# A query tile's matmuls spread over one attention step fewer

**Profiler page.** How to read it: one execution, slowest core, us unless ns; L and a number is a source line. 1 busy time by engine, 2 the same in 40 slices (tenths; PEclk the granted TensorE clock), 3 DMA queues, 4 the chain that set the end, 5 groups by cost and what they waited for, 6 DMA issues and landing times.

```text
span 3636.0 us, 48539 instructions; the slowest of 8 cores (3567.5 to 3636.0 us)
## 1 busy us (share of the span) xinstructions
PE 3489.9 (96%) x18304; PEld 1723.1 (47%) x18304; DVE 1314.4 (36%) x1431; ACT 1137.9 (31%) x1365; POOL 263.9 (7%) x392
## 2 busy tenths in 40 slices
PE   3999999999999999999998999999999999999995
PEld 2444444444444444444443344565555555544463
DVE  3132213222047888788778300360000000012225
ACT  2122212221157777777777200130000000000003
POOL 1000000000001111111111101010000000000000
PEclk9999999999999999999999999999999999999997
DMA  7932213232522232223222455587444554455436
GB/s 175 189 143 87 89 64 122 89 101 97 169 61 47 44 62 50 44 53 65 47 45 53 89 93 102 97 161 128 92 82 82 93 93 82 81 111 99 90 72 220
DMA packets 126126, 342.25 MB, mean 94 GB/s; under 512 B 44080, under 2 KB 73392, under 8 KB 102576
## 3 DMA queue, kind: packets, MB, share of 16 engines
q0 software_dynamic: 39744, 191.91, 29.4%
q1 hardware_dynamic: 86128, 146.96, 12.2%
HBM read 484.57 MB, written 46.14 MB: 146 GB/s over the span
## 4 chain that ended last, share of the span: by engine, by line
PE 89%; ACT 4%; issue 3%; DVE 2%; DMA 2%; POOL 0%; SPq 0%; ACTq 0%; DVEq 0%; POOLq 0%
PE pp L645 21%; PE pp L417 12%; PE pp L404 11%; PE pp L556 10%; PE pp L474 9%; PE pp L657 9%; PE pp L524 3%; PE pp L526 3%; PE pp L509 3%; PE pp L507 3%; ACT pex L795 2%; PE pp L388 2%; PE pp L429 2%; DVE acc L970 1%; DMA yout<-oqr 1%
## 5 line engine op out<-in xcount | busy, mean ns | idle before, releaser
L645 PE MATMUL pp<-attn,slabs 128*128 128x512 bf16 (+1 forms) x4096 | 777.6, 353 | 3.8 <-DMA slabs<-wgd 3.8
L795 ACT ACTIVATE pex<-pp,bsb 128x1024 bf16<-128x1024 f32 (+1 forms) x632 | 678.9, 1085 | 190.2 <-PE pp L509 140.2
L970 DVE TENSOR_TENSOR acc<-acc,pex 128x1024 f32<-128x1024 f32 x488 | 601.4, 1232 | 102.5 <-ACT pex L795 70.0
L645 PEld LDWEIGHTS pp<-attn,slabs 128*128 128x128 bf16 x4096 | 400.9, 98 | 376.6 <-issue 5.5
L474 PE MATMUL pp<-xto,wq 128*128 128x384 bf16 (+1 forms) x2048 | 485.6, 352 | 17.0 <-ACT q L770 16.9
L417 PE MATMUL pp<-xnt,wk 128*128 128x512 bf16 x2048 | 447.9, 379 | 0.0
L404 PE MATMUL pp<-wv,xnt 128*128 128x512 bf16 x1792 | 400.5, 379 | 0.0
L556 PE MATMUL pp<-ring,attn 128*128 128x512 bf16 (+1 forms) x2016 | 391.1, 355 | 1.0 <-ACT ytm L814 1.0
L657 PE MATMUL pp<-ring,x 128*128 128x512 bf16 (+1 forms) x2016 | 387.5, 355 | 0.0
L474 PEld LDWEIGHTS pp<-xto,wq 128*128 128x128 bf16 x2048 | 196.8, 98 | 244.1 <-issue 41.2
L417 PEld LDWEIGHTS pp<-xnt,wk 128*128 128x128 bf16 x2048 | 199.3, 98 | 235.0
(11 more groups left out here) (66 smaller groups left out, 1915.1 us busy)
## 6 DMA issues: line engine op xcount, KB each, us to landing
xs<-xb SPq DMA_DIRECT2D x64, 1024.0 KB, 7.0
slabs<-wgd POOLq DMA_DIRECT2D x64, 1024.0 KB, 10.1
wq<-wqd POOLq DMA_DIRECT2D x32, 1024.0 KB, 7.8
ring<-wdd POOLq DMA_DIRECT2D x64, 512.0 KB, 6.3
ring<-w3d POOLq DMA_DIRECT2D x64, 512.0 KB, 6.2
yout<-oqr SPq DMA_DIRECT2D x24, 416.0 KB, 4.9
wv<-wvd POOLq DMA_DIRECT2D x16, 512.0 KB, 28.9
wk<-wkd POOLq DMA_DIRECT2D x8, 1024.0 KB, 66.1
```

The costliest lines, as they stand in the source:

```text
L645: mm = t.matmul(pp[:, bank, 0:w], M.slabs[:, slab, i, :], attn[:, i, tok], start=(i == 0), stop=(i == IC - 1))
L795: s.activation(M.pex[:, n % R.npex, 0:w], src[:, 0:w], AF.Exp, bias=bsb[:, SHIFT_COL:SHIFT_COL + 1]).then_inc(s_exp, 1)
L970: v.tensor_tensor(both, both, ex.rearrange("p (a c) -> p a c", a=2), ALU.add).then_inc(s_add, 1)
```

**Old kernel.**

- time, median of 3: 3638.24 us (3638.23 to 3639.19)
- profiled execution, its own time: 3638.03 us
- its span on the slowest core (core 7): 3636.0 us
- TensorE (PE) busy: 3489.9 us, 96%
- VectorE (DVE) busy: 1314.4 us, 36%
- ScalarE (ACT) busy: 1137.9 us, 31%
- chain that ended last: PE 89%, ACT 4%, issue 3%, DVE 2%, DMA 2%
- query matmuls (L474) on core 7: 2048, first at 1006.9 us, last at 1975.6 us
- query matmuls (L474) on core 0: 3072, first at 634.8 us, last at 1501.6 us

**Computes.**

```python
qkv = layernorm(x) @ w_qkv.T                       # q: 32 heads, k and v: 8 heads
scores = einsum('bskgd,btkd->bkgst', qh, kh) / sqrt(128)
probs = softmax(where(causal, scores, min))
attn = einsum('bkgst,btkd->bskgd', probs, vh).reshape(B, S, 4096)
x = x + layernorm(attn @ w_dense.T)
x12 = layernorm(x) @ w12.T + b12
x1, x2 = split(x12, 2)
x = x + layernorm((silu(x1) * x2) @ w3.T + b3)
```

**Change tried.** The matmuls of a tile are handed out over `hi - lo - 1` steps instead of `hi - lo`; the count is cut off at 32, and where the interval has one step nothing changes. In step `hi`, the last of the tile, no query matmul is left.

```diff
         lo, hi = self.qdone[j - 1], self.qdone[j]
-        return j * IC + (IC * (n - lo)) // (hi - lo)
+        return j * IC + min(IC, (IC * (n - lo)) // max(1, hi - lo - 1))
```

**Estimate beforehand.** Attention was taken as bound by TensorE, with query matmuls filling ScalarE's time. Core 0's 3616.6 us plus 92 turns at 1.30 us (120, less about 8) gave about 3728, with 2 us to time 3729; likeliest 3728, range 3695 to 3742.

**After the run.** Change in run time: +2.1%.

The changed kernel takes 3714.46 us (median; 3712.32 to 3715.06 us), the kernel before 3638.23 us: a ratio of 1.0207, 95% interval 1.0187 to 1.0227. It is slower by 76 us. The prediction was 3728 us in a range of 3695 to 3742. (Ratios and ranges here leave out executions in which one die ran at a lower clock; medians are over all.)

The account below looks back on a forecast made before the run.

Parts of the forecast that it names:

- The chain at the turn: Tile turn: next step's exponential, then eviction, then next tile's first matmul; ScalarE's order fixes it, finishing sooner doesn't move the eviction.
- That the slowest core would change: Core 0 goes from 3616.6 to about 3728 us, core 7 ends near 3671; cores 0 and 4 become slowest.
- some 35 were given: Core 7, 3.2 matmuls a step: loses 0.6 us in each of 60 turns, some 35 us.
- The price of a turn: Core 0's tile turns: 1.30 us becomes idle at each of 92, 120 us, with about 8 us taken off.
- just cover: Core 0's turn: 8 matmuls (1.30 us) plus weigh and scores (0.90 us) just cover the exponential and eviction chain.
- 8 us off: Core 0: about 8 us off the 120 for turns with a short exponential, a sum in between, or fewer fillers.
- The way to no loss that was named: Eviction released by the tile's last matmul, not the exponential: core 7's waits vanish, 3638 - 17 = 3621 us.

**Why the prediction was right, and which term was too large.**

**The main cause.** The change is slower because it takes the query matmuls out of the step in which TensorE needs them as cover. At each turn from one query tile to the next, the next tile writes the same PSUM bank and has to wait for ScalarE's eviction, and ScalarE's program puts that eviction behind one more exponential. On core 0, from the kernel before to the changed one, the recorded waits before query matmuls rose from 9.5 us in 22 times to 97.5 us in 90 times, and the stretch from the first to the last query matmul from 866.8 to 963.1 us. Two runs tie the loss to this place: with portions as large but the empty step put first in the tile the kernel took 3630.85 us, and with the change as it is but the eviction ahead of that exponential 3623.87 us, both without such a wait on core 0, against 3714.46 us for the change.

**The chain at the turn: right for the changed kernel.** The prediction said that the eviction would not move ahead of the exponential however soon the tile ends. In one turn of the changed kernel, on core 0, it starts at 703.38 us, 1.01 us after the exponential's start, though the recorded end of the tile's last matmul is 701.29 us. In the Trainium skill, "PSUM — Partial Sum Buffer", section "Engine vs sequencer instructions", ScalarE's queue is called strict FIFO; the trace agrees: at all but the first of the 92 turns of that core the eviction starts 0.10 us before the recorded end of the exponential ahead of it, and never earlier.

**That the slowest core would change: right.** Cores with nine blocks have 92 turns with 8 matmuls each in the step that was emptied, those with seven about 60 with 3 or 4. Core 0 was given 3728 and came to 3709.8 us, core 7 was given 3671 and came to 3662.6; its stretch of query matmuls grew from 968.7 to 999.4 us, by 30.7, where some 35 were given. With the change on the seven-block cores alone, the nine-block cores stayed at 3617.7 and 3614.7 us and the kernel took 3671.22 us.

**The price of a turn: too large.** The step that missed is that the 8 matmuls of the last step "just cover" the chain of exponential and eviction on core 0, so that all of their 1.30 us becomes new idle time, 112 us in all after 8 us off. The stretch of core 0 grew by 96.3 us, 1.05 us for each of 92 turns. With the eviction moved ahead of the exponential in the changed kernel, no turn waits and the stretch lasts 849.1 us. Measured from there, the changed kernel idles 114.0 us at its turns, close to the 112, but the kernel before had already idled 17.7 us, which the prediction put at nothing on core 0. That the 112 came so close is in part luck, as it holds for the mean and not for the turns: most of them idle between 0.5 and 1.9 us. (The sum itself, 3616.6 + 112 + 2, gives 3731 us and not 3729; nothing hangs on it.)

The prediction also took the chain as fixed at every turn. But in the kernel before, the eviction hung at most turns on the tile's own last matmul. One turn of its core 0, together with the scores ahead of it:

```profile
1002.04 0.38 PE L509 MATMUL pp<-q,ksl 128*128 128x512 bf16 x1
1002.25 1.46 PE L474 MATMUL pp<-xto,wq 128*128 128x384 bf16 x8
1002.62 1.11 ACT L795 ACTIVATE pex<-pp,bsb 128x1024 bf16<-128x1024 f32 x1 [1.05 <-PE pp L509]
...
1003.81 0.49 ACT L770 ACTIVATE q<-pp 128x384 bf16<-128x384 f32 x1
```

The 8 matmuls end at 1003.71 and the eviction starts at 1003.81, 1.19 us after the exponential's start; without them it is 1.01 us. Of the 92 evictions ahead of a turn in the kernel before, 67 start 0.09 to 0.15 us behind the recorded end of the tile's last matmul. That it is the matmul that releases them is read from this distance; in the changed kernel with the eviction moved ahead of the exponential, where the trace names the matmul as releaser, it is 0.10 us too. From the scores to the next tile's first matmul it was 2.41 us (1002.04 to 1004.45) and is 2.22 us (701.78 to 704.00). So a turn like this loses 1.30 - 0.19 = 1.11 us.

Other turns lose more or less than that. Take as idle at a turn what lies beyond the usual distance from one matmul to the next (0.22 us behind one of 512 columns, 0.16 behind one of 384). In 22 turns of core 0 ScalarE also has a reciprocal to make just ahead of the exponential. There the eviction starts 0.10 us before the recorded end of the exponential in the kernel before too, so the chain was fixed as the prediction had it, and the idle time rose from 13.2 to 41.6 us, 1.29 us each. These are also the 22 turns with a recorded wait in the kernel before. In the other 70 it rose from 4.0 to 70.5 us, only 0.95 us each. A turn with a reciprocal in the changed kernel:

```profile
1000.21 0.60 ACT L781 ACTIVATE rec<-pp 128x512 f32<-128x512 f32 x1 [1.48 <-PE pp L536]
...
1000.90 0.63 ACT L783 ACTIVATE rec<-rec 128x512 f32<-128x512 f32 x1
...
1001.43 1.10 ACT L795 ACTIVATE pex<-pp,bsb 128x1024 bf16<-128x1024 f32 x1
...
1002.43 0.48 ACT L770 ACTIVATE q<-pp 128x384 bf16<-128x384 f32 x1
...
1003.06 1.78 PE L474 MATMUL pp<-xto,wq 128*128 128x384 bf16 x10 [1.70 <-ACT q L770]
```

**The way to no loss that was named: it exists, but the change hadn't taken it.** The prediction gave 3621 us for an eviction released by the tile's last matmul. The change together with an eviction ahead of that exponential took 3623.87 us, and there the trace names the tile's last matmul as the eviction's releaser. With the old spread the same edit to ScalarE's order took 3645.79 us, as TensorE then waits for exponentials that stand behind the eviction (24.1 us against 7.1 on core 0).

**What stays open.** Whether a second bank for the query tiles would also take the loss away was not tried: the attention uses all eight. The Trainium skill, "Perfetto Trace Analysis", section "Matmuls", has independent matmul groups rotate through PSUM banks so that one's evacuation overlaps the next one's matmuls; no run here shows what that would bring, and the two runs without a wait hid the eviction with one bank.

**What to carry to other kernels.**

Where filler work stands on a busy engine matters at the places where another engine's chain would otherwise be waited for. Before moving it, find the step in which it covers such a chain, and leave that step full. Finishing a buffer earlier brought nothing here while the engine that empties it had its turn fixed in program order: move producer and consumer together, as here 3714.46 and 3645.79 us for either alone became 3623.87 us for both. When sizing a removed cover, first look what was idle there already (here 17.7 us), and whether the chain itself hung on the removed work, since then it gets shorter too (in the turn shown by 0.19 us of 1.30).

**What the runs showed of the hardware.**

An engine that looks saturated can still hide waits in a profile with modelled matmul ends. A 512-column matmul has 0.38 us in the trace, but the next one starts 0.21 to 0.22 us later, so the first 0.17 us of a wait are not recorded as one. In one turn of the changed kernel the last matmul ahead of the wait starts at 702.64 us and the next at 704.00: the stop from 702.64 + 0.21 on is 1.15 us, recorded as 0.98. On core 0 of the kernel before, 9.5 us of such waits were recorded, yet the stretch lasts 866.8 us there and 849.1 us in the run in which the eviction is moved ahead of the exponential and nothing waits for it, 17.7 us less. The 22 recorded waits with 0.17 us each added make 13.2 us of this; 4.0 us more stand at turns without a recorded wait.
